# Reciprocals of the softmax sums moved from ScalarE to VectorE through DMAs, and two accumulator sets in a latent attention

**Trace summary.** How to read it: one execution, slowest core, us unless ns; L and a number is a source line. 1 busy time by engine, 2 the same in 40 slices (tenths; PEclk the granted TensorE clock), 3 DMA queues, 4 the chain that set the end, 5 groups by cost and what they waited for, 6 DMA issues and landing times.

```text
span 3060.5 us, 52349 instructions; the slowest of 8 cores (3046.4 to 3060.5 us)
## 1 busy us (share of the span) xinstructions
PE 2764.5 (90%) x14752; PEld 1219.4 (40%) x14752; DVE 1773.9 (58%) x3649; ACT 2028.4 (66%) x2564; POOL 746.9 (24%) x1039
## 2 busy tenths in 40 slices
PE   5889898989898988897999998999999997699999
PEld 3433343334333433333444443344444442244444
DVE  5666766666666666654444454666666655353543
ACT  3589899999999999993545453455555553344445
POOL 3311111111111111212322221233233223263431
PEclk9999999999999999998999999999999997799999
DMA  9200000000000000631423250111111103213221
GB/s 219 79 22 6 10 6 10 6 9 6 10 6 10 7 10 6 102 92 44 101 100 117 97 148 24 34 33 35 38 34 32 34 12 78 77 48 114 107 101 76
DMA packets 72911, 160.72 MB, mean 53 GB/s; under 512 B 8640, under 2 KB 42304, under 8 KB 72512
## 3 DMA queue, kind: packets, MB, share of 16 engines
q1 hardware_dynamic: 66880, 137.45, 13.6%
q0 software_dynamic: 5760, 19.93, 4.2%
HBM read 124.97 MB, written 50.33 MB: 57 GB/s over the span
## 4 chain that ended last, share of the span: by engine, by line
PE 73%; ACT 11%; DVE 7%; issue 5%; DMA 2%; POOL 1%; ACTq 0%; SPq 0%; DVEq 0%; POOLq 0%
PE psum L687 11%; PE psum L724 10%; ACT pt L993 9%; PE psum L743 8%; PE psum L778 7%; PE psum L768 7%; PE psum L855 4%; PE psum L836 3%; PE psum L845 2%; PE psum L920 2%; PE psum L881 2%; PE psum L877 2%; PE psum L586 2%; PE psum L757 2%; PE psum L790 2%
## 5 line engine op out<-in xcount | busy, mean ns | idle before, releaser
L993 ACT ACTIVATE pt<-psum 128x1024 bf16<-128x1024 f32 (+3 forms) x1152 | 1041.6, 950 | 75.2 <-PE psum L687 63.1
L687 PE MATMUL psum<-QB,KB 128*128 128x512 bf16 (+3 forms) x2304 | 647.8, 363 | 89.9 <-ACT pt L993 79.1
L724 PE MATMUL psum<-pt,VB 128*128 128x512 bf16 (+3 forms) x2304 | 646.2, 362 | 63.5 <-DVE accs L1231 45.9
L1216 DVE TENSOR_SCALAR pt<-pt 128x1024 bf16<-128x1024 bf16 x896 | 421.1, 482 | 356.8 <-ACT pt L993 354.4
L1029 ACT ACTIVATE hid<-psum,b_s 128x512 bf16<-128x512 f32 x512 | 349.6, 688 | 352.1 <-PE psum L768 347.2
L1457 POOL TENSOR_TENSOR atn<-accs,lnd 64x512 bf16<-64x512 f32 x128 | 165.6, 1294 | 1072.4 <-ACT lnd L1006 1047.6
L1341 DVE TENSOR_REDUCE mx<-psum 128x1 f32<-128x384 f32 (+2 forms) x512 | 254.9, 539 | 230.8 <-PE psum L881 212.1
L687 PEld LDWEIGHTS psum<-QB,KB 128*128 128x128 bf16 x2304 | 182.8, 97 | 425.2 <-issue 348.3
L724 PEld LDWEIGHTS psum<-pt,VB 128*128 128x128 bf16 x2304 | 216.5, 97 | 312.1 <-issue 112.5
L1110 ACT ACTIVATE pc<-psum 128x1024 bf16<-128x1024 f32 (+2 forms) x192 | 190.4, 992 | 213.5 <-PE psum L903 213.5
L768 PE MATMUL psum<-pl,W_v 128*128 128x512 bf16 x1024 | 305.5, 380 | 4.9 <-DVE atc L1356 3.9
(11 more groups left out here) (121 smaller groups left out, 3519.9 us busy)
## 6 DMA issues: line engine op xcount, KB each, us to landing
xa<-x SPq DMA_DIRECT2D x32, 512.0 KB, 9.2
att<-aD SPq DMA_DIRECT2D x16, 1024.0 KB, 8.6
xr<-x SPq DMA_DIRECT2D x32, 512.0 KB, 9.4
x2D<-xr SPq DMA_DIRECT2D x32, 512.0 KB, 2.7
xc<-x2D SPq DMA_DIRECT2D x32, 512.0 KB, 3.8
xr<-x2D SPq DMA_DIRECT2D x32, 512.0 KB, 7.8
out<-xr SPq DMA_DIRECT2D x32, 512.0 KB, 2.7
aD<-atn SPq DMA_DIRECT2D x64, 128.0 KB, 1.8
```

What stands on the lines that cost most here:

```text
L687: ins = e.matmul(bank((g % 2) * 2 + h, o, 512), KB[s][h][:, u * 128:u * 128 + 128], QB[s][h][:, c * 512 + o:c * 512 + 512], start=True, st ...
L724: ins = e.matmul(bank(4 + h, o, 512), VB[p // 2 % 2][:, vo + h * 64:vo + h * 64 + 128], pt[(g - LAG) % 6][:, h * 512 + o:h * 512 + 512], s ...
L993: e.activation(out=pt[g % 6][:].rearrange("p (h j) -> p h j", h=2)[:, :, o:512], in_=psum[:, (g % 2) * 1024:(g % 2) * 1024 + 1024] .rearra ...
L1216: e.tensor_scalar(out=pg, in0=pg, scalar1=P_HI, scalar2=P_LO, op0=ALU.min, op1=ALU.max).then_inc(sem["pt_rdy"], 1)
```

**Old kernel.**

| what | value |
|---|---|
| measured, three runs | 3062.3, 3416.97 and 3278.85 us |
| the profiled execution's own time | 3062.01 us |
| its span on the slowest core | 3060.5 us (3046.4 to 3060.5 over the eight) |
| granted TensorE clock, mean of each core | 0.976 to 0.980 |
| TensorE busy | 2764.5 us, 90% |
| ScalarE busy | 2028.4 us, 66% |
| VectorE busy | 1773.9 us, 58% |
| GpSimd busy | 746.9 us, 24% |
| latent attention, from first to last lnd of a chunk | 165.0 to 1397.3 us |

**Reference program.**

```python
x = x + attn_a(layernorm(x))          # the change is in here
x = x + ffn(layernorm(x))
x = x + attn_b(layernorm(x))          # window of 256
x = x + ffn(layernorm(x))

def attn_a(x):                        # 16 heads, 64 + 32 (rope) wide
    c_q, c_kv = x @ W_DQ, x @ W_DKV   # 256 wide
    Q = concat(c_q @ W_UQ, rope(c_q @ W_QR))
    K = concat(c_kv @ W_UK, rope(x @ W_KR))
    V = c_kv @ W_UV
    s = clip(Q @ K.T, -80, 80)
    w = softmax(where(causal, s, -inf) / sqrt(96))
    return (w @ V) @ W_O
```

**Change tried.** The accumulator gets two sets of banks, 4 and 5 for even chunks and 6 and 7 for odd ones, and the copy of a set comes two units later in VectorE's order. The projections lose their own banks: they use the set that the current chunk doesn't, only from the fifth unit after a chunk's start until the set is needed. The three activations go. In their place a DMA gathers one row of sums for each head, 512 numbers, into 16 partitions of 32; VectorE inverts the 32x32 tile six units after its copy; one DMA stores it to DRAM and two spread it again over 64 partitions each. All of them are issued in order by the queue that also stores the outputs.

```diff
 def pair_sides(NC, p):
...
-    units = sum(4 * c + 4 for c in range(NC)) - 8
+    rooms, start = [], 0
+    for c in range(NC):
+        last = min(start + 4 * c + 4 + LAG - 1, 2 * NC * (NC + 1))
+        rooms.append(list(range(start + LAG + 2, last)))
+        start += 4 * c + 4
+    places = [(c, r[2 * i], r[2 * i + 1]) for c, r in enumerate(rooms) for i in range(len(r) // 2)]
     sides = {}
     for i, unit in enumerate(todo):
-        for half in range(2):
-            sides.setdefault(4 + (2 * i + half) * units // (2 * len(todo)), []).append(unit + (half,))
+        c, first, second = places[i * len(places) // len(todo)]
+        sides.setdefault(first, []).append(unit + (0, c))
+        sides.setdefault(second, []).append(unit + (1, c))
...
+        def acc_banks(n):
+            return (4 + n % 2 * 2, 5 + n % 2 * 2)
+
+        def side_bank(p, c, side):
+            return acc_banks(p * NC + c + 1)[side % 2]
...
+            def gather_sums(n):
+
+                b = n % 2
+                e.wait_ge(sem["acc_sb"], n + 1)
+                if n >= 2:
+                    e.wait_ge(sem["rec_sb"], n - 1)
+                for h in range(2):
+                    row = 64 - h * 64
+                    e.dma_start(out=sums[b][h * 16:h * 16 + 16, :],
+                                in_=accs[b][row:row + 1, h * 512:h * 512 + 512].rearrange("o (a j) -> o a j", a=16)
+                                ).then_inc(sem["sum_ld%d" % b], 16)
+
+            def spread_recips(n):
+
+                b = n % 2
+                e.wait_ge(sem["rec_sb"], n + 1)
+                if n >= 2:
+                    e.wait_ge(sem["rec_ld%d" % b], 32 * (n // 2))
+                e.dma_start(out=rD[b].rearrange("h (a j) -> (h a) j", a=16), in_=recs[b][:]
+                            ).then_inc(sem["rec_st%d" % b], 16)
+                e.wait_ge(sem["rec_st%d" % b], 16 * (n // 2 + 1))
+                if n:
+                    e.wait_ge(sem["atn_sb"], 2 * n)
+                for h in range(2):
+                    e.dma_start(out=lnd[h * 64:h * 64 + 64, :],
+                                in_=rD[b, h:h + 1, :].broadcast_to([64, 512])
+                                ).then_inc(sem["rec_ld%d" % b], 16)
+
             for n in range(NPC):
                 p, c = divmod(n, NC)
+                if n == 0 or c:
+                    gather_sums(n)
+                spread_recips(n)
+                if c == NC - 1 and n + 1 < NPC:
+                    gather_sums(n + 1)
                 e.wait_ge(sem["atn_sb"], 2 * (n + 1))
                 e.dma_start(out=aD[p, :, c * 512:c * 512 + 512], in_=atn[n % 2][:]
...
-                        if n:
-                            e.wait_ge(sem["acc_sb"], n)
+                        if n >= 2:
+                            e.wait_ge(sem["acc_sb"], n - 1)
+                        for b in acc_banks(n):
+                            take(b)
+                            drained.pop(b, None)
...
-                if g - LAG - 1 in ENDS:
-                    n = ENDS[g - LAG - 1]
-                    e.wait_ge(sem["acc_sb"], n + 1)
-                    if n:
-                        e.wait_ge(sem["atn_sb"], 2 * n)
-                    e.activation(out=lnd[0:64, :], in_=accs[n % 2][64:128, 0:512], func=AF.Ln)
-                    e.activation(out=lnd[64:128, :], in_=accs[n % 2][0:64, 512:1024],
-                                 func=AF.Ln).then_inc(sem["ln_sb"], 1)
-                    e.wait_ge(sem["ln_sb"], n + 1)
-                    e.activation(out=lnd[:], in_=lnd[:], func=AF.Exp, scale=-1.0).then_inc(sem["rec_sb"], 1)
...
+            def invert(n):
+                e.wait_ge(sem["sum_ld%d" % (n % 2)], 32 * (n // 2 + 1))
+                if n >= 2:
+                    e.wait_ge(sem["rec_st%d" % (n % 2)], 16 * (n // 2))
+                e.reciprocal(out=recs[n % 2][:], in_=sums[n % 2][:]).then_inc(sem["rec_sb"], 1)
...
-                if g - LAG + 2 in ENDS:
-                    n = ENDS[g - LAG + 2]
-                    e.wait_ge(sem["pv_ps"], g - LAG + 3)
+                if g - LAG in ENDS:
+                    n = ENDS[g - LAG]
+                    e.wait_ge(sem["pv_ps"], g - LAG + 1)
                     if n >= 2:
                         e.wait_ge(sem["atn_sb"], 2 * (n - 1))
-                    e.tensor_copy(out=accs[n % 2][:], in_=psum[:, 2048:3072]).then_inc(sem["acc_sb"], 1)
+                    e.tensor_copy(out=accs[n % 2][:], in_=psum[:, 2048 + n % 2 * 1024:3072 + n % 2 * 1024]).then_inc(sem["acc_sb"], 1)
+                if g - LAG - 6 in ENDS:
+                    invert(ENDS[g - LAG - 6])
...
-                e.wait_ge(sem["rec_sb"], n + 1)
+                e.wait_ge(sem["rec_ld%d" % (n % 2)], 32 * (n // 2 + 1))
```

More of the change, by code:

```diff
@@ L27 @@
 NEG = -1.0e30
+LAG = 3
 class Seen:
@@ L197, in build @@
     aD2 = dscr("aD2", [NP, 128, S])
+    rD = dscr("rD", [2, 2, 512], F32)
     with ExitStack() as stk:
@@ L272, in build @@
         atn = [put("atn%d" % i, 512, BF16) for i in range(2)]
+        sums = [put("sums%d" % i, 32, F32, 32) for i in range(2)]
+        recs = [put("recs%d" % i, 32, F32, 32) for i in range(2)]
         assert _[0] <= mid, _
@@ L358, in build @@
              "k0_ps", "q0_ps", "v0_ps", "k0_sb", "q0_sb", "v0_sb", "k_ps", "q_ps", "v_ps", "k_sb", "q_sb", "v_sb")
-        sems("sc_ps", "ex_sb", "pt_rdy", "pv_ps", "acc_sb", "ln_sb", "rec_sb", "atn_sb", "atn_st0", "atn_st1")
+        sems("sc_ps", "ex_sb", "pt_rdy", "pv_ps", "acc_sb", "sum_ld0", "sum_ld1", "rec_sb", "rec_st0", "rec_st1",
+             "rec_ld0", "rec_ld1", "atn_sb", "atn_st0", "atn_st1")
         sems("att_ld0", "att_ld1", "att_ld2", "xr_ld0", "xr_ld1", "xr_ld2", "xr_ld3",
@@ L398, in build @@
         GP = G // NP
-        LAG = 3
         ENDS = {g: i for i, g in enumerate(g for g, x in enumerate(A2U) if x[2] == x[3] - 1)}
+        def acc_banks(n):
+            return (4 + n % 2 * 2, 5 + n % 2 * 2)
+        def side_bank(p, c, side):
+            return acc_banks(p * NC + c + 1)[side % 2]
         firsts = [("identbf", ident), ("cst", cst)]
@@ L689, in tensor_program @@
                     ins.then_inc(sem["sc_ps"], 1)
-                    for kind, cc, i, half in SIDES[p].get(g % GP, []):
-                        b = 6 + side % 2
+                    for kind, cc, i, half, at_c in SIDES[p].get(g % GP, []):
+                        b = side_bank(p, at_c, side)
                         side += half
                         if half == 0:
+                            if p * NC + at_c:
+                                e.wait_ge(sem["acc_sb"], p * NC + at_c)
                             take(b)
@@ L723, in tensor_program @@
                     for h in range(2):
-                        ins = e.matmul(bank(4 + h, o, 512), VB[p // 2 % 2][:, vo + h * 64:vo + h * 64 + 128],
+                        ins = e.matmul(bank(acc_banks(n)[h], o, 512), VB[p // 2 % 2][:, vo + h * 64:vo + h * 64 + 128],
                                        pt[(g - LAG) % 6][:, h * 512 + o:h * 512 + 512],
@@ L983, in scalar_program @@
                            in_=bank(b).rearrange("p (m x j) -> p m x j", m=4, x=2)).then_inc(sem["v0_sb"], 1)
-            for g in range(G + LAG + 2):
-                if g < G:
+            for g in range(G):
                     p, c, u, nk = A2U[g]
@@ L1185, in vector_program @@
                     put_queries(b, 0, i, c, "q0_sb")
+            def invert(n):
[3 more added lines that the diff above has]
+                e.reciprocal(out=recs[n % 2][:], in_=sums[n % 2][:]).then_inc(sem["rec_sb"], 1)
             e.wait_ge(sem["const_ld"], 16 * len(smalls))
             side = 0
-            for g in range(G + LAG):
+            for g in range(G + LAG + 7):
                 if g < G:
                     p, c, u, nk = A2U[g]
-                    for kind, cc, i, half in SIDES[p].get(g % GP, []):
-                        b = 6 + side % 2
+                    for kind, cc, i, half, at_c in SIDES[p].get(g % GP, []):
+                        b = side_bank(p, at_c, side)
                         side += half
```

**Outcome.** The kernel now needs 1.0% more time.

The changed kernel takes 3,096.97 us in the median against 3,064.55 us for the kernel before, run beside it; the ratio is 1.0103, with a 95% interval from 1.0089 to 1.0117. It is slower by 1%, clear of the noise, where a gain of 4% was forecast. (The medians include executions in which the cores of a die ran at a lower clock; the ratios here leave those out.)

The account below looks back on a forecast made before the run. ScalarE was taken to set the pace in the latent attention, with TensorE close behind. From 3,062 us, less 122 and 25, plus 20 and 8, came 2,943 us; predicted 2,940, range 2,900 to 3,005 us.

Parts of the forecast that it names:

- The transfers were taken to land in 1.8 us: Latent attention, VectorE: each reciprocal, 5.6 us behind its copy, mostly finds its data; waits counted as 8 us in the sum.
- The rival named in the forecast: Transfers land in about 9 us, VectorE blocks some 4 us at 64 chunks: 256 us, about 3,170; slower by over 2%: 0.04.
- The queue was expected to run late at pair starts: Short chunks at each pair's start: VectorE waits perhaps 1.5 us for 8 pairs, 12 us, some of it hidden.
- 122 us off ScalarE: Latent attention: three activations per chunk removed, 1.90 us at 64 chunks, all counted as gain on the bounding engine.
- priced it at 20 us: TensorE becomes the limit where projections are dense: 35 us together, less the few it already cost, so 20 us given back.
- 25 us were expected from TensorE no longer waiting for the single accumulator: TensorE's 45.9 us wait for the accumulator's copy goes; part shows again as ScalarE's wait for scores, so 25 us gained.

**Why the prediction was wrong.**

The forecast was 2,940 us; the kernel took 3,096.97, 1.0103 of the kernel before.

**The main cause.** VectorE, which works through its instructions in order, was made to wait for sums that a DMA gathers, and everything behind it in the loop (clamps, values products, scores, exponentials) waited too. Most of the loss is in the last of the eight head pairs, which went from 148.3 to 197.0 us: there three small transfers in a row (the store of the reciprocals, their spreading, the next gather) crawl among the weight loads of the next stage, and VectorE stood still for 23.6 and 25.2 us for two of its reciprocals. With these weight loads moved behind the pair it took 162.9 us. With the gathers left out, and VectorE's wait for them, the whole kernel ran at 0.9941 of the kernel before, not 1.0103; with the reciprocals back on ScalarE and all else of the change kept, at 1.0025.

**The transfers were taken to land in 1.8 us and mostly hide behind six units, so that their waits cost 8 us in all.** This is the step that turned the sign. From the first accumulator copy to the last the changed kernel takes 1,258.5 us, and 1,209.7 with the gathers left out: 49 us. The 1.8 us was the median of 64 output stores over the whole kernel before, and it held where no bulk loads run: there a gather lands in 1.7 us and the small store in 1.4. Beside the weight loads the store took 7.3 us and the gather 8.4. The rival named in the forecast, landing in about 9 us at every one of 64 chunks, came true for a few chunks of the last pair, where one wait grew to 25 us because the next gather is issued only after the store, the spreading and the multiplication of the chunk before. The kernel before stored its outputs there just as slowly, and VectorE had nothing to wait for in them:

```profile
aD<-atn SPq DMA_DIRECT2D x8, 128.0 KB, 8.3
```

**The queue was expected to run late at pair starts, for 12 us, some of it hidden.** It was, in the place named: VectorE waited 34.9 us there, 14 times. With the gathers issued ahead of the other chunk's transfers these waits vanished and pairs 1 to 6 (of 0 to 7) took 899.5 us instead of 919.7, so they cost 20 us. Besides the wait, TensorE came out of it at a lower clock, with windows of 0.50 to 0.61 granted; over these six pairs the mean is 0.98, and 0.99 with the gathers issued ahead.

**122 us off ScalarE were counted in full, as all of it on the bounding engine.** The three activations went, but where nothing stalls a chunk became shorter by only 0.4 to 1.2 us and not by 1.9. TensorE was 88% busy by the profile and needed 1.07 us for a unit with half a projection, against ScalarE's 0.93; as soon as ScalarE was faster, TensorE set the pace. In 30 us of the last chunk of a pair that also projects values TensorE is busy 29.73 us and ScalarE 28.09, where it was 28.43 and 29.53 before. With half of the projections' work left out that chunk fell from 32.0 to 30.5 us. The forecast had seen this and priced it at 20 us for the whole kernel; with no gathers at all six pairs gained 34 us of the 91 that ScalarE was relieved of in them (48 times 1.90), so 57 us did not come back. VectorE's waits for outputs that were left in these pairs (18.6 us) can account for a part of the 57 at most.

**25 us were expected from TensorE no longer waiting for the single accumulator.** Worth nothing: with two sets, the new places and ScalarE's reciprocals the kernel took 1.0025 of the time (0.9998 to 1.0052). The values product's 37.3 us of waits for the copy were gone, and TensorE's waits for ScalarE rose from 60.4 to 91.5 us. ScalarE bound the loop, and a wait of TensorE that ScalarE's work covers is not time.

**What stays open.** Of the 49 us of the last pair 34 go with the weight loads; that the rest is the activations' loads in the same queue and the waits at the pair's start is read from the timeline and was not tried by itself. How much of the 20 us at the pair starts, and of the loss in the last pair, is the slow clock rather than the wait was not separated: from 1,250 to 1,300 us of the changed kernel it was 0.57 and then 0.70, against 1.00 in the last pair before.

**What to carry to other kernels.**

Before an in-order engine that sits inside the loop is given a wait for a DMA, ask for the transfer's landing time in the worst stretch it must live through (beside weight loads, behind bulk loads of its own queue), not for its median, and follow the whole chain until the next transfer of that kind is issued. Work taken from the bounding engine is worth only the distance to the next one: cost the second engine unit by unit, with the dense stretches apart. And a wait that disappears on an engine that doesn't bind comes back as a wait for the one that does.

**What the runs showed of the hardware.**

Small transfers of the one queue slow down beside bulk loads of the other: a 4 KB store went from 1.4 to 7.3 us. The Trainium skill ("DMA: Bandwidth & Descriptors", Queues, rings and completion order) says that each of the shared engines takes turns between the queues that have work for it, a packet at a time; the rows agree in that the small transfers were delayed and not blocked, but show no packet by itself. VectorE's reciprocal of a 32x32 tile takes 0.33 us, against 1.90 us that the three activations held ScalarE, so the arithmetic was nearly free; the way there and back was not.
